# Cross attention on eight cores: the vectors' rows first in SyncE's queue, Wk and Wq in two loads, x on 128 partitions

### What does this kernel compute?

```python
def _L0_xattn_ref(q_feat, kv_feat, Wq, bq, Wk, bk, Wv, bv, Wd, bd, g_q, be_q, g_kv, be_kv):
    qn = _layer_norm(q_feat, g_q, be_q)       # q_feat: x, (16, 224, 512)
    kvn = _layer_norm(kv_feat, g_kv, be_kv)   # kv_feat: ctx, (16, 750, 384)
    q = jnp.einsum('bnq,eq->bne', qn, Wq) + bq
    k = jnp.einsum('bmk,ek->bme', kvn, Wk) + bk
    v = jnp.einsum('bmk,ek->bme', kvn, Wv) + bv
    scores = jnp.einsum('bne,bme->bnm', q, k)
    attn = jax.nn.softmax(scores, axis=-1)
    ctx = jnp.einsum('bnm,bme->bne', attn, v)
    hidden = jnp.einsum('bne,fe->bnf', ctx, Wd) + bd
    return q_feat + hidden
```

### Which lines change?

Three edits. The vectors' rows are issued by SyncE, as the first entry of its queue, and no longer by ScalarE. Wk and Wq come in two loads of two blocks each; on the host the two blocks of a partition are put beside one another, so a partition's row is 7 KB in place of 3.5 KB, and a block's users wait for the load of its pair. x's tile has 128 partitions in place of 112: the host repeats the first 16 rows below the 112, and every use of x takes `x[0:NR]`. The queue's order was block 0, block 1, x half 0, block 2, x half 1, block 3; it is the vectors, blocks 0 and 1, x half 0, blocks 2 and 3, x half 1. In the diff, the further uses of x that now take `x[0:NR]` are left out.

```diff
@@ -113,7 +113,7 @@
             wkq = sb("wkq", [P, EC, KD + QD], on=early)
             wkg, wkc = (sb(n, [P, EC, WK], on=early) for n in ("wkg", "wkc"))
             ca_acc, ca_part = (sb(n, [P, KD], on=early) for n in ("ca_acc", "ca_part"))
-            x = sb("x", [NR, TILES, QD], on=early)
+            x = sb("x", [P, TILES, QD], on=early)
             xt_hi, xt_lo = (sb(n, [P, QC, XE], F32R, on=early) for n in ("xt_hi", "xt_lo"))
             a_hi, a_lo = (sb(n, [P, QC, KD], F32R, on=early) for n in ("a_hi", "a_lo"))
         wvd_hi = sb("wvd_hi", [P, EC, KD + E], F32R)
@@ -136,7 +136,7 @@
         vec_rows_loaded = sem("vec_rows_loaded")
         vecs_turned = sem("vecs_turned")
         vecs_ready = sem("vecs_ready")
-        wkq_loaded = [sem(f"wkq_loaded{e}") for e in range(EC)]
+        wkq_loaded = [sem(f"wkq_loaded{i}") for i in range(EC // 2)]
         x_loaded = [sem(f"x_loaded{b}") for b in range(PB)]
         x_cols_loaded = sem("x_cols_loaded")
         ctx_loaded = [sem(f"ctx_loaded{b}") for b in range(PB)]
@@ -251,18 +251,17 @@
         @block.sync
         def _(sp):
-            def load_wkq(e):
-                sp.dma_start(wkq[:, e, :], wkq_in[e]).then_inc(wkq_loaded[e], 16)
+            def load_wkq(i):
+                sp.dma_start(wkq[:, 2 * i:2 * i + 2, :], wkq_in[i]).then_inc(wkq_loaded[i], 16)
             def load_x(b):
                 sp.dma_start(x[:, b * NT:(b + 1) * NT, :], x_in[b]).then_inc(x_loaded[b], 16)
+            sp.dma_start(vec_rows[:], vecs_in).then_inc(vec_rows_loaded, 16)
             load_wkq(0)
+            load_x(0)
             load_wkq(1)
-            load_x(0)
-            load_wkq(2)
             load_x(1)
-            load_wkq(3)
             for b in range(PB):
                 for k in range(KC):
                     sp.dma_start(raw_t[b][:, k, :], ctx_cols_in[b, k]).then_inc(ctx_t_loaded[b][k], 16)
@@ -309,7 +308,7 @@
                 into = ps[:, A_BANK0 + qc, 0:KD + 1]
                 at = KD + qc * P
                 start, stop = e == 0, e == EC - 1
-                pe.wait_ge(wkq_loaded[e], 16)
+                pe.wait_ge(wkq_loaded[e // 2], 16)
                 pe.wait_ge(wkc_ready, e + 1)
                 pe.wait_ge(ck_ready, e + 1)
                 last = nc.tensor.matmul(into, wkq[:, e, at:at + P], wkc[:, e, 0:KD + 1], start=start, stop=stop)
@@ -590,7 +589,6 @@
                 nc.scalar.activation(c_hi[:, k, b * N:(b + 1) * N], cw[:, b, k, :], ACT.Identity,
                                      bias=vec("be_kv")[:, k:k + 1]).then_inc(c_hi_ready, 1)
-            act.dma_start(vec_rows[:], vecs_in).then_inc(vec_rows_loaded, 16)
             for e in range(EC - 1):
                 centre_wk(e)
             for t in range(NT):
@@ -660,7 +658,7 @@
             def scale_wk(e):
                 if e == 0:
                     dve.wait_ge(k_rows_filled, 1)
-                dve.wait_ge(wkq_loaded[e], 16)
+                dve.wait_ge(wkq_loaded[e // 2], 16)
                 nc.vector.tensor_tensor_reduce(out=wkg[:, e, 0:KD], in0=wkq[:, e, 0:KD], in1=ps[:, G_ROW_BANK, 0:KD], scale=1.0,
                                                scalar=0.0, op0=ALU.mult, op1=ALU.add,
                                                accum_out=k_sum[:, e:e + 1]).then_inc(k_sum_ready, 1)
@@ -679,7 +677,7 @@
             def x_stats_of(t):
                 if t % NT == 0:
                     dve.wait_ge(x_loaded[t // NT], 16)
-                nc.vector.bn_stats(x_stats[:, t, :], x[:, t, :]).then_inc(x_stats_done, 1)
+                nc.vector.bn_stats(x_stats[:, t, :], x[0:NR, t, :]).then_inc(x_stats_done, 1)
             def x_variance(b):
                 for t in range(b * NT, (b + 1) * NT):
@@ -1037,10 +1035,11 @@
     x, ctx = np.asarray(inputs["x"]), np.asarray(inputs["ctx_768"])
     vecs = np.ascontiguousarray(np.concatenate([weight(n) for n in VECTORS]).reshape(NV, P))
-    wkq = np.concatenate([weight("Wk"), weight("Wq")], axis=1).reshape(EC, P, KD + QD)
+    wkq = np.concatenate([weight("Wk"), weight("Wq")], axis=1).reshape(EC // 2, 2, P, KD + QD).transpose(0, 2, 1, 3)
     wd_rows = weight("Wd").reshape(EC, P, E).transpose(1, 0, 2)
     wvd = np.concatenate([weight("Wv"), weight("Wd").T], axis=1).reshape(EC, P, KD + E)
     x_rows = x.reshape(B, NT, NR, QD).transpose(0, 2, 1, 3)
+    x_rows = np.concatenate([x_rows, x_rows[:, :P - NR]], axis=1)
     x_cols = x.reshape(CORES, NB, EC, P).transpose(0, 3, 2, 1)
```

More of the change, by code:

```diff
@@ L324, in turn_x @@
                 for t in range(TILES):
-                    last = nc.tensor.transpose(ps[:, XT_BANK0 + qc, t * NR:(t + 1) * NR], x[:, t, qc * P:(qc + 1) * P],
+                    last = nc.tensor.transpose(ps[:, XT_BANK0 + qc, t * NR:(t + 1) * NR], x[0:NR, t, qc * P:(qc + 1) * P],
                                                ident[0:NR, 0:NR])
@@ L529, in normalise_x @@
                 act.wait_ge(x_shift_ready, t // NT + 1)
-                nc.scalar.activation(x[:, t, :], x[:, t, :], ACT.Identity, scale=x_rstd[:, t:t + 1],
+                nc.scalar.activation(x[0:NR, t, :], x[0:NR, t, :], ACT.Identity, scale=x_rstd[:, t:t + 1],
                                      bias=x_shift[:, t:t + 1]).then_inc(x_normed_act, 1)
@@ L690, in normalise_x @@
                 dve.wait_ge(x_rstd_ready, t // NT + 1)
-                nc.vector.tensor_scalar(x[:, t, :], x[:, t, :], x_mv[:, t, 0:1], x_rstd[:, t:t + 1], ALU.subtract,
+                nc.vector.tensor_scalar(x[0:NR, t, :], x[0:NR, t, :], x_mv[:, t, 0:1], x_rstd[:, t:t + 1], ALU.subtract,
                                         ALU.mult).then_inc(x_normed_dve, 1)
@@ L720, in dot_t @@
                     dve.wait_ge(ca_bq_ready, 1)
-                nc.vector.tensor_tensor_reduce(out=x[:, i, :], in0=x[:, i, :], in1=ps[0:NR, U_BANK, :], scale=1.0,
+                nc.vector.tensor_tensor_reduce(out=x[0:NR, i, :], in0=x[0:NR, i, :], in1=ps[0:NR, U_BANK, :], scale=1.0,
                                                scalar=ca_bq[0:NR, KC:KC + 1], op0=ALU.mult, op1=ALU.add,
```

### Where does the old version spend its time?

How to read it: one execution, slowest core, us unless ns; L and a number is a source line. 1 busy time by engine, 2 the same in 40 slices (tenths; PEclk the granted TensorE clock), 3 DMA queues, 4 the chain that set the end, 5 groups by cost and what they waited for, 6 DMA issues and landing times.

```text
span 85.0 us, 1343 instructions; the slowest of 8 cores (75.4 to 85.0 us)
## 1 busy us (share of the span) xinstructions
PE 79.0 (93%) x455; PEld 69.9 (82%) x455; DVE 55.9 (66%) x158; ACT 42.6 (50%) x73; POOL 44.6 (52%) x57
## 2 busy tenths in 40 slices
PE   2776999999999999999999999999999999999970
PEld 2554555559799999999999888889999999999960
DVE  0043686955889888927366898456887569995440
ACT  3202208448994068999404999972990051520000
POOL 4013658679889994999999990799000000000000
PEclk9999999988888888888888888888888888888888
DMA  0999999999997298999930000000000000004331
GB/s 5 275 213 226 259 210 324 420 384 279 273 329 302 47 299 140 321 299 336 347 146 0 4 0 0 0 0 0 0 0 8 0 0 0 0 4 159 116 109 57
DMA packets 4191, 12.51 MB, mean 147 GB/s; under 512 B 477, under 2 KB 1527, under 8 KB 3799
## 3 DMA queue, kind: packets, MB, share of 16 engines
q1 hardware_dynamic: 4144, 12.40, 49.0%
q10 hardware_dynamic: 39, 0.01, 0.1%
HBM read 11.49 MB, written 0.92 MB: 146 GB/s over the span
## 4 chain that ended last, share of the span: by engine, by line
PE 90%; DMA 4%; DVE 2%; ACT 1%; issue 0%; DVEq 0%
PE ps L315 16%; PE ps L414 11%; PE ps L292 9%; PE ps L293 9%; PE ps L291 9%; PE ps L449 6%; PE ps L450 6%; PE ps L451 6%; DMA vec_rows<-in_vecs 4%; PE ps L339 3%; PE ps L338 3%; PE ps L341 3%; PE ps L325 2%; PE ps L304 1%; PE ps L422 1%; PE ps L352 1%
## 5 line engine op out<-in xcount | busy, mean ns | idle before, releaser
L315 PE MATMUL ps<-wkc,wkq 128*128 128x385 f32 x32 | 13.7, 592 | 1.0 <-ACT wkc L525 1.0
L987 POOL TENSOR_TENSOR z_lo<-z,z_hi 125x384 fp32r<-125x384 f32 x12 | 11.7, 1006 | 2.6 <-ACT z_hi L558 2.6
L315 PEld LDWEIGHTS ps<-wkc,wkq 128*128 128x128 f32 x32 | 7.2, 233 | 6.5 <-issue 4.4
L982 POOL TENSOR_TENSOR rt_lo<-raw_t,rt_hi 128x750 fp32r<-128x750 f32 x6 | 10.8, 1819 | 1.5 <-ACT rt_hi L543 1.5
L449 PE MATMUL ps<-pt_hi,z_hi 125*128 125x224 f32 x36 | 11.3, 313 | 0.0
L291 PE MATMUL ps<-g_hi,rt_hi 128*125 128x224 f32 x36 | 11.0, 305 | 0.0
L451 PE MATMUL ps<-pt_hi,z_lo 125*128 125x224 f32 x36 | 11.0, 305 | 0.0
L450 PE MATMUL ps<-pt_lo,z_hi 125*128 125x224 f32 x36 | 10.9, 304 | 0.0
L292 PE MATMUL ps<-g_lo,rt_hi 128*125 128x224 f32 x36 | 10.8, 301 | 0.0
L293 PE MATMUL ps<-g_hi,rt_lo 128*125 128x224 f32 x36 | 10.8, 301 | 0.0
L993 POOL TENSOR_TENSOR wvd_lo<-wvd,wvd_hi 128x512 fp32r<-128x512 f32 (+1 forms) x8 | 9.0, 1145 | 1.3 <-ACT wvd_hi L562 1.3
(11 more groups left out here) (112 smaller groups left out, 192.6 us busy)
## 6 DMA issues: line engine op xcount, KB each, us to landing
z<-in_ctx SPq DMA_DIRECT2D x2, 1152.0 KB, 18.0
raw_t<-in_ctx_cols SPq DMA_DIRECT2D x6, 375.0 KB, 14.8
wkq<-in_wkq SPq DMA_DIRECT2D x4, 448.0 KB, 8.5
wvd<-in_wvd SPq DMA_DIRECT2D x4, 448.0 KB, 7.7
wd_rows<-in_wd_rows SPq DMA_DIRECT2D x1, 1024.0 KB, 11.7
x<-in_x SPq DMA_DIRECT2D x2, 448.0 KB, 10.0
x_cols<-in_x_cols SPq DMA_DIRECT2D x1, 896.0 KB, 12.0
out<-x_cols SPq DMA_DIRECT2D x8, 112.0 KB, 1.8
```

The costliest lines, as they stand in the source:

```text
L315: last = nc.tensor.matmul(into, wkq[:, e, at:at + P], wkc[:, e, 0:KD + 1], start=start, stop=stop)
L982: nc.gpsimd.tensor_tensor(rt_lo[b][:, k, :], raw_t[b][:, k, :], rt_hi[b][:, k, :].bitcast(F32), ALU.subtract).then_inc(rt_split, 1)
L987: nc.gpsimd.tensor_tensor(z_lo[b][0:MK, j, :], z[b][0:MK, j, :], z_hi[b][0:MK, j, :].bitcast(F32), ALU.subtract).then_inc(z_split[b], 1)
```

### How fast was the old version?

| what | before |
|---|---|
| time of the slowest core, median of 2 runs | 87.41 us (87.1 to 87.72) |
| the profiled execution's own time | 86.85 us |
| its span | 85.0 us |
| TensorE busy (PE) | 79.0 us, 93% |
| VectorE (DVE) / ScalarE (ACT) / GpSimd (POOL) busy | 55.9 / 42.6 / 44.6 us |
| Wk and Wq: loads, size, median us to landing | 4, 448 KB each, 8.5 |
| x: loads, size, median us to landing | 2, 448 KB each, 10.0 |

### Faster or slower?

The edit cost 2.7% of the run time.

The changed kernel takes 89.77 us (median of 11 runs, 89.23 to 90.33), the kernel before 87.21 us (median of 10 runs, 87.0 to 88.88). The ratio is 1.0273, with a 95% interval of 1.0222 to 1.0325: slower by 2.7%. The ratio is taken over executions in which the cores of both dies ran alike, so it is not exactly the quotient of the two medians (1.029). Measured again beside it, the kernel before stands 0.2 us under its first two runs.

A forecast was written before the change was run, and what follows sets the result against it. The prediction took TensorE's nearly gapless chain from the fold's start at 7.06 us to bound the kernel. A fold 2.4 us later, less 0.4 us for the clock, gave +2.0 us and 89.4 us, between 86.7 and 91.2.

The forecast's parts named there:

- slower as the likeliest case: Whole kernel: slower by over 2% had chance 0.46, within 2% 0.42, faster by over 2% 0.12.
- The start of the fold moves the end: From 7.06 us on, TensorE waits almost without a gap, so moving its fold of Wq and Wk moves the end.
- The first scaling would wait for both blocks and start at 8.0 us: First scaling of Wk, at 5.56 us before, waits for the joint load of both blocks; taken as 8.0.
- The load's rate would be unchanged: Joint load of Wk's first two blocks: at an unchanged rate about 8.3 us, plus about 0.4 for the vectors' issue.
- From the scaling to the fold 1.5 us, so the fold 2.4 us later: TensorE's fold follows the first scaling by 1.5 us, so it starts at about 9.5, 2.4 us later.
- Earlier vectors buy nothing: Ahead of the first scaling: vectors landing a microsecond earlier gain nothing, as the scaling waits for the joint load.
- The later second pair and x are hidden: Loads during the fold: the second pair and x's second half come later, but a late-starting fold hides them.
- The slow stretch moves along with the fold: Start of the fold's 28 matmuls (11.93 us): weight loads 0.64 us apart until 11.69; this stretch shifts with the fold.
- 0.4 us given back by a later fall of the clock to 0.81: TensorE's clock of 0.81 may also be granted later, which gives back 0.4 us of the loss.
- the forecast of +2.0: Whole kernel: the predicted net change after the fold's 2.4 us delay and the 0.4 us given back.

### Why was the prediction right, and where a term was not?

The prediction was 89.4 us with a range of 86.7 to 91.2, slower as the likeliest case; the kernel took 89.77. The main cause of the loss is the wait for the second block that the joint load brings: a kernel that differs from the one before only in that its first scaling also waits for the second block's load lost as much as one with the joint loads and nothing else of the change (ratio 1.0284, 1.0206 to 1.0362, against 1.0297, 1.0234 to 1.0361), and with the joint loads split again the changed kernel was back at 1.0042 (0.9994 to 1.0089). It reached the end because TensorE runs the first matmuls of the fold at half rate (9 in 5.81 us on the slowest core, then 13 in 3.85): with 20 transposes without use put into TensorE's idle gap ahead of the fold, the changed kernel took 0.9966 (0.991 to 1.0023) of the time of the one before.

- **The start of the fold moves the end.** Right for this kernel, and not in general. Behind the fold's 28 matmuls both kernels need 66.0 us, so it is the end of these matmuls that counts. With the 20 transposes the fold started as late (median 9.45 against 9.41 us) and the loss was gone.
- **The first scaling would wait for both blocks and start at 8.0 us.** Right, with 0.3 us too little on the slowest core: 8.34 there, 7.04 to 8.69 on the eight (median 7.92), against 5.56 and 5.04 to 5.87 before.
- **The load's rate would be unchanged.** Right. The pair landed 6.95 us after its issue at 1.22, at 8.17; the second of two separate blocks was waited for until 8.31 on the slowest core before. On the eight cores that block landed at 7.0 to 8.3 us and the pair at 6.9 to 8.5. Rows of 7 KB in place of 3.5 KB brought nothing. By the GB/s line of the page some 1.0 MB had moved by 6.6 us (6, 224 and 217 GB/s in slices of 2.21 us), more than the pair's 0.9 MB, and still the pair was there only at 8.17: so other loads moved bytes in that time as well. The Trainium skill, page "DMA: Bandwidth & Descriptors", section "Why a DMA increments its semaphore by 16 and not by 1", says that a load runs on up to 16 engines that finish independently, and that only the full count means that all has landed. By that rule the last engine to finish decides; the gap between 6.6 and 8.17 us fits that and shows no more, as no row here names an engine.
- **From the scaling to the fold 1.5 us, so the fold 2.4 us later.** Right in the 1.5 (9.84 - 8.34); the shift was 2.78 us on the slowest core and 2.4 in the median of the cores.
- **Earlier vectors buy nothing.** Right: TensorE turned them at 3.42 in place of 3.94 us, and VectorE then stood idle for 4.40. What was missed is that they can cost something: with them first and nothing else changed, four cores of eight waited for the first block until 6.21 to 6.35 us, where in the kernel before the first scaling started at 5.04 to 5.87. That kernel took 87.75 us against 87.47, a difference too small to settle; whether it costs time stays open.
- **The later second pair and x are hidden.** Right: the last block was ready for TensorE at 17.55 us on the slowest core, and TensorE was so far behind with earlier matmuls that it turned to x only at 21.82, against 16.85 and 18.43 before.
- **The slow stretch moves along with the fold.** Right in direction, under-sized: it grew from 4.6 to 5.8 us on the slowest core, and the 28 matmuls from 11.93 to 12.54, which is 0.6 us that the sum lacked. That is in part the choice of the core: on the eight cores the 28 matmuls took 10.9 to 12.1 us before (median 11.7) and 10.9 to 12.6 after (11.9). The runs also show more than the step said. With the 20 transposes in the idle gap the fold ran at full rate from its first matmul on all eight cores, and the loss was gone. So the wait is the cause, and the half rate is what lets it reach the end. Not all of this is settled. The kernel before gained too when 5 transposes filled its gap of 1.0 us (86.70 against 87.47 us, a ratio of 0.991), although on its two slowest cores the slow stretch stayed. With both gaps filled the changed kernel is thus 0.5% behind (0.9966 against 0.991, on two chips), at the edge of its interval, and it still turns to x later (median 18.55 against 17.39 us).
- **0.4 us given back by a later fall of the clock to 0.81.** This term failed. On the slowest cores the clock fell at about 17.0 us before and 19.9 after, so 2.0 and 2.5 us ahead of the end of the 28 matmuls: it moved along with the work, and a fall that moves along gives nothing back. Behind that end both ran at 0.81, for 66.0 us each. On the other cores that fell, it came 1.4 to 3.4 us ahead of that end before and 0.1 to 3.4 after, so some of them did get a little back; they do not set the time.

With the terms as the two traces have them the sum is 2.78 + 0.61 + 0 = 3.4 us, the distance of the two spans. The medians lie 2.56 apart, since the two profiled executions lie 0.38 above and 0.36 below theirs; the forecast of +2.0 was so close in part by that, which is luck: the two terms that it had too small (0.4 and 0.6 us) and the one that did not come (0.4) all lie on the same side. Its starting point, 87.41 us, also lay 0.2 above the later median of the kernel before.

On the half rate the Trainium skill, page "TensorE: Matmul & The Clock Gate", section "What's actually happening", says that "the default state is throttled, and activity releases the throttle". The trace agrees: after 4.35 us without a matmul the granted clock was 0.51 for the fold's first 5.81 us and 1.00 behind them, and with the gap filled 24 matmuls took 8.00 us. The length of the gap alone does not tell, though: in a kernel with the pairs split again, one core of eight ran at full rate from its first matmul behind an unfilled gap of 1.00 us, where another with the same gap began at half rate.

### What carries over to other kernels?

Before two loads are joined, look which of them the first consumer needs: a joint load lands with its last part, and here 2.8 us of waiting on the slowest core bought no rate. A trace in which TensorE is busy without a gap can still have slack in it, where its start runs at half rate behind a stretch of idleness; count matmuls per microsecond by window, and compare the end of a stage with the time at which its last operand was ready. A few matmuls without use in such a gap are cheap to try, but look at every core and at many executions: 5 of them left the slow stretch on two cores of eight, and with 20 of them most executions had cores at a clock of 0.84, and took 88 us in place of 79.

### What did the runs show of the hardware?

- **The slow stretch without a clock record.** In the kernel before the granted clock read 1.00 while 8 matmuls took 4.63 us and the next 16 took 4.81. The spacing of the weight loads (0.64 against 0.32 us) is the surer sign.
- **Neighbours take turns.** After, cores 0, 2, 5 and 6 scaled first at 7.04 to 7.50 us and cores 1, 3, 4 and 7 at 8.34 to 8.69: one of each pair 0/1, 2/3, 4/5, 6/7 came first and the other 1.0 to 1.6 us later. With the vectors first alone it was again one of each pair (0, 3, 5 and 7 at 5.04 to 5.05, the others at 6.21 to 6.35), and so it was with the joint loads alone and with the pairs split again. The two cores of a pair seem to compete for something in their loads; this is argued from the pattern, and no run isolated it.
- **The filled gap and the granted clock.** On the chip where nearly all cores kept 1.00, cores fell to about 0.84 in 7 of 10 runs with 20 transposes in the gap, and in 2 of 19 runs of the kernel before. The number of runs is small, and why it is so was not tried. The trace with 5 transposes in the gap shows the fall to 0.81 at 11.6 to 15.9 us on its eight cores; on the same chip, with the vectors first and no transposes more, the two cores that fell did so at 16.4 and 16.6 us.
